# Attention's projections with 128 and 64 channels contracted, high and low parts stacked

## The edit

Weights of the QK, V and output projections are laid out as 128 channels in chunk 0, and in chunk 1 the last 64 channels twice, on partitions 0 to 63 and 64 to 127. The turned rows follow: chunk 0 holds 128 channels, high part and, in a tile of its own, low part; chunk 1 holds the high part of the last 64 channels on partitions 0 to 63 and their low part on 64 to 127. The turned rows of the last 64 channels are therefore written to PSUM twice, the second time by a plain matmul with the identity. A projection of one tile is five matmuls where it was six. The products of chunk 0 that need only high parts (`heads`) of QK are issued ahead of the others (`rests`). The zero padding and its memsets go, but for the low weights of chunk 1.

```diff
-        n1t = [buf(f"n1t_{a}", [128, 2, ROWS], F32R) for a in ("hi", "lo")]
+        n1t, n1t_lo = buf("n1t", [128, 2, ROWS], F32R), buf("n1t_lo", [128, ROWS], F32R)
...
-        att_t = [buf(f"att_t_{a}", [128, 2, ROWS], F32R) for a in ("hi", "lo")]
+        att_t, att_t_lo = buf("att_t", [128, 2, ROWS], F32R), buf("att_t_lo", [128, ROWS], F32R)
...
+        m_both = m_bank[:, 0:2 * ROWS].rearrange("p (c t) -> p c t", c=2)
...
+                def turn_both(src, done):
+
+                    for t in range(2):
+                        pe.transpose(m_both[:, 0, t * T:(t + 1) * T], src[:, t, 0:128], identity[0:T, 0:T])
+                        pe.transpose(m_both[0:C - 128, 1, t * T:(t + 1) * T], src[:, t, 128:C], identity[0:T, 0:T])
+                        mm = pe.matmul(m_both[C - 128:128, 1, t * T:(t + 1) * T], src[:, t, 128:C], identity[0:T, 0:T],
+                                       start=True, stop=True, skip_group_check=True)
+                    mm.then_inc(done, 1)
+
+                def rests(out, x_, low, t, w):
+                    tok = slice(t * T, (t + 1) * T)
+                    pe.matmul(out, low[:, tok], whi[:, 0, w], start=False, stop=False, skip_group_check=True)
+                    pe.matmul(out, x_[:, 1, tok], whi[:, 1, w], start=False, stop=False, skip_group_check=True)
+                    return pe.matmul(out, x_[:, 1, tok], wlo[:, 1, w], start=False, stop=True, skip_group_check=True)
+
+                def heads(out, x_, t, w):
+                    tok = slice(t * T, (t + 1) * T)
+                    pe.matmul(out, x_[:, 0, tok], whi[:, 0, w], start=True, stop=False, skip_group_check=True)
+                    pe.matmul(out, x_[:, 0, tok], wlo[:, 0, w], start=False, stop=False, skip_group_check=True)
...
+                def qk_heads(at):
+                    if at is None:
+                        return
+                    first_image(at, w_ready, 5)
+                    first_image(at, pad_set, 1)
+                    wait(pe, n1hi_done, at, 1, 1)
+                    for t in range(2):
+                        wait(pe, emb_sum[t], at, 1, 2, IMAGES)
+                        heads(q_bank[t][0:T, 0:2 * C], n1t, t, QK)
+
                 def qk(at, t):
...
                     if t == 0:
-                        first_image(at, w_ready, 5)
-                        first_image(at, pad_set, 6)
                         bank_over(pe, at, "N1T")
-                    wait(pe, emb_sum[t], at, 1, 2, IMAGES)
-                    for c in range(2):
-                        mm = split3(pe, q_bank[t][0:T, 0:2 * C], n1t[0][:, c, t * T:(t + 1) * T],
-                                    n1t[1][:, c, t * T:(t + 1) * T], whi[:, c, QK], wlo[:, c, QK], c == 0, c == 1)
-                    mm.then_inc(qk_done[t], 1)
+                    rests(q_bank[t][0:T, 0:2 * C], n1t, n1t_lo, t, QK).then_inc(qk_done[t], 1)
...
                     scores_t(i(6), 3)
 
+                    qk_heads(i(2))
+
                     qk(i(2), 0)
...
-                for w in (whi, wlo, *n1t, *att_t):
-                    dve.memset(w[CH:128].bitcast(F32), 0.0).then_inc(pad_set, 1)
+                dve.memset(wlo[C - 128:128, 1, :].bitcast(F32), 0.0).then_inc(pad_set, 1)
...
                     wait(dve, n1hi_done, at, 1, 1)
-                    dve.tensor_tensor(n1t[1][0:CH].rearrange("p a b -> p (a b)"), m_half,
-                                      n1t[0][0:CH].bitcast(F32).rearrange("p a b -> p (a b)"), ALU.subtract)\
+                    half = slice(C - 128, 128)
+                    dve.tensor_tensor(n1t_lo[:], m_both[:, 0, :], n1t[:, 0, :].bitcast(F32), ALU.subtract)
+                    dve.tensor_tensor(n1t[half, 1, :], m_both[half, 1, :], n1t[half, 1, :].bitcast(F32), ALU.subtract)\
                         .then_inc(m_read, 1)
```

More of the change, by code:

```diff
@@ L270, in attention @@
         p0 = [p[0:T] for p in p0_all]
-        raw = p0_all[0][0:CH].rearrange("p a b -> p (a b)")[:, 0:2 * (4 * C + ALL_E)].rearrange("p (c n) -> p c n", c=2)
+        raw = p0_all[0][:].rearrange("p a b -> p (a b)")[:, 0:2 * (4 * C + ALL_E)].rearrange("p (c n) -> p c n", c=2)
         raw_emb = p0_all[1][:].rearrange("p a b -> p (a b)")[:, 0:KIN * C].rearrange("p (k c) -> p k c", k=KIN)
@@ L433, in _ @@
                 sp.dma_start(raw[:, :, PJ], w_proj).then_inc(const_loaded, 16)
-                sp.dma_start(raw[:, :, RT], w_router).then_inc(const_loaded, 16)
+                sp.dma_start(raw[0:CH, :, RT], w_router).then_inc(const_loaded, 16)
                 sp.dma_start(lower_raw, lower).then_inc(const_loaded, 16)
@@ L576, in n1_turn @@
                     wait(pe, n1_done, at, 1, 1)
-                    turn(n1, n1t_done)
+                    turn_both(n1, n1t_done)
+                def qk_heads(at):
[7 more added lines that the diff above has]
+                        heads(q_bank[t][0:T, 0:2 * C], n1t, t, QK)
                 def qk(at, t):
@@ L596, in v @@
                     for t in range(2):
-                        for c in range(2):
-                            mm = split3(pe, m_rows[:, t, :], n1t[0][:, c, t * T:(t + 1) * T],
-                                        n1t[1][:, c, t * T:(t + 1) * T], whi[:, c, VV], wlo[:, c, VV], c == 0, c == 1)
+                        heads(m_rows[:, t, :], n1t, t, VV)
+                        mm = rests(m_rows[:, t, :], n1t, n1t_lo, t, VV)
                     mm.then_inc(v_done, 1)
@@ L707, in att_turn @@
                     wait(pe, onorm, at, 1, 1)
-                    turn(att, att_tr)
+                    turn_both(att, att_tr)
                 def project(at):
@@ L714, in project @@
                     for t in range(2):
-                        for c in range(2):
-                            mm = split3(pe, m_rows[:, t, :], att_t[0][:, c, t * T:(t + 1) * T],
-                                        att_t[1][:, c, t * T:(t + 1) * T], whi[:, c, PJ], wlo[:, c, PJ], c == 0, c == 1)
+                        heads(m_rows[:, t, :], att_t, t, PJ)
+                        mm = rests(m_rows[:, t, :], att_t, att_t_lo, t, PJ)
                     mm.then_inc(proj_done, 1)
@@ L807, in _ @@
                 for c in range(2):
-                    act.copy(whi[0:CH, c, :], raw[:, c, 0:4 * C]).then_inc(w_ready, 1)
+                    act.copy(whi[:, c, :], raw[:, c, 0:4 * C]).then_inc(w_ready, 1)
                 def normalised(at, n, src, dst, done):
@@ L844, in n1_hi @@
                     wait(act, v_done, at, 1, 0)
-                    act.copy(n1t[0][0:CH].rearrange("p a b -> p (a b)"), m_half).then_inc(n1hi_done, 1)
+                    act.copy(n1t[:], m_both).then_inc(n1hi_done, 1)
                 def values(at):
@@ L911, in att_hi_part @@
                     wait(act, proj_done, at, 1, 0)
-                    act.copy(att_t[0][0:CH].rearrange("p a b -> p (a b)"), m_half).then_inc(att_hi, 1)
+                    act.copy(att_t[:], m_both).then_inc(att_hi, 1)
                 def n2_copy(at):
@@ L969, in _ @@
                 dve.wait_ge(w_ready, 2)
-                for c in range(2):
-                    dve.tensor_tensor(wlo[0:CH, c, :], raw[:, c, 0:4 * C], whi[0:CH, c, :].bitcast(F32), ALU.subtract)\
+                for c, p in enumerate((128, C - 128)):
+                    dve.tensor_tensor(wlo[0:p, c, :], raw[0:p, c, 0:4 * C], whi[0:p, c, :].bitcast(F32), ALU.subtract)\
                         .then_inc(w_ready, 1)
-                dve.tensor_copy(router_w[:], raw[:, :, RT]).then_inc(w_ready, 1)
+                dve.tensor_copy(router_w[:], raw[0:CH, :, RT]).then_inc(w_ready, 1)
                 dve.tensor_copy(plan["lower"][:], lower_raw).then_inc(const_ready, 1)
@@ L985, in _ @@
                 dve.wait_ge(plan_set, PLAN_SET)
-                dve.wait_ge(pad_set, 8)
+                dve.wait_ge(pad_set, 3)
                 def sum_rows(at, t):
@@ L1081, in att_lo @@
                     wait(dve, att_hi, at, 1, 1)
-                    dve.tensor_tensor(att_t[1][0:CH].rearrange("p a b -> p (a b)"), m_half,
-                                      att_t[0][0:CH].bitcast(F32).rearrange("p a b -> p (a b)"), ALU.subtract)\
+                    half = slice(C - 128, 128)
+                    dve.tensor_tensor(att_t_lo[:], m_both[:, 0, :], att_t[:, 0, :].bitcast(F32), ALU.subtract)
+                    dve.tensor_tensor(att_t[half, 1, :], m_both[half, 1, :], att_t[half, 1, :].bitcast(F32), ALU.subtract)\
                         .then_inc(m_read, 1)
@@ L2271 @@
 _DEVICE = [("x", (IMAGES, 128, KIN, ROWS)), ("w_emb", (128, KIN, C)), ("tok_rows", (T, 2, C)), ("pos", (T, 2, C)),
-           ("gamma", (C,)), ("beta", (C,)), ("w_qk", (CH, 2, 2 * C)), ("w_v", (CH, 2, C)), ("w_proj", (CH, 2, C)),
+           ("gamma", (C,)), ("beta", (C,)), ("w_qk", (128, 2, 2 * C)), ("w_v", (128, 2, C)), ("w_proj", (128, 2, C)),
            ("w_router", (CH, 2, ALL_E)), ("b_router", (ALL_E,)), ("turns", (T, 2, 2, CH)),
@@ L2306, in _halves, with _stacked @@
     return np.ascontiguousarray(w.reshape(2, CH, -1).transpose(1, 0, 2))
```

(6 more changed lines are left out.)

## The computation

```python
h = tok(x)                                   # patches @ W + b, class token, positions, layernorm, gamma, beta
h = h + attn(layernorm(h))                   # 12 heads of 16
h = h + moe(layernorm(h))                    # 4 + 4 experts, top-1, capacity

def attn(x, w_qkv, w_proj):
    qkv = einsum('btc,fc->btf', x, w_qkv)    # three of 192x192
    q, k = rope(q), rope(k)
    scores = where(causal, q @ k.T / sqrt(D), min)
    out = softmax(scores) @ v
    return einsum('btc,fc->btf', out, w_proj)
```

## The kernel as it stood

| | |
|---|---|
| Time, median of 3 | 2064.91 us (2059.41 to 2067.20) |
| The profiled execution | 2071.33 us, span 2069.5 us |
| Busy over the span: PE, PEld | 85%, 76% |
| Busy over the span: DVE, ACT, POOL | 72%, 54%, 59% |
| Window 800 to 1100 us: PE, DVE, ACT, POOL busy | 280.46, 265.37, 193.44, 228.80 us |
| Granted TensorE clock in that window | 1.00 |

### Its profile

One profiled execution on the slowest core, in us unless ns is written; L12 is line 12 of the kernel. 1 busy time (PEld: TensorE's weight loads), 2 busy tenths in 40 slices (PEclk: granted clock), 3 DMA queues, 4 the chain that ended last, 5 costly groups with the idle time before them and its releaser, 6 DMA issues. The chain is left out here.

```text
span 2069.5 us, 52707 instructions
## 1 busy us (share of the span) xinstructions
PE 1754.6 (85%) x17731; PEld 1576.4 (76%) x17731; DVE 1494.3 (72%) x3795; ACT 1120.3 (54%) x2261; POOL 1221.7 (59%) x1653
## 2 busy tenths in 40 slices
PE   2689999999999999999999998357889998986874
PEld 2578787778778887888788876247889998976774
DVE  3478888888888888889888974466696664544443
ACT  2256666666666666666666664123456664644433
POOL 3356667777777777777777763401126666543444
PEclk9789999999999999999999995568899999998887
DMA  2345556666666666666666643461223768315350
GB/s 77 111 119 149 143 168 193 183 184 189 195 182 182 190 192 184 183 193 195 185 179 190 195 131 106 148 236 43 61 69 120 252 240 312 127 50 153 62 142 5
DMA packets 156451, 321.62 MB, mean 155 GB/s; under 512 B 40617, under 2 KB 98194, under 8 KB 156204
## 3 DMA queue, kind: packets, MB, share of 16 engines
q1 hardware_dynamic: 130508, 277.68, 44.2%
q0 software_dynamic: 25696, 40.79, 7.5%
HBM read 358.51 MB, written 124.48 MB: 233 GB/s over the span
## 5 line engine op out<-in xcount | busy, mean ns | idle before, releaser
L1062 DVE TENSOR_REDUCE s_row_max<-psum 100x4 f32<-100x800 f32 (+2 forms) x320 | 282.1, 899 | 17.9 <-PE psum L635 16.4
L883 ACT ACTIVATE s_p_k<-psum 100x800 f32<-100x800 f32 (+2 forms) x320 | 240.2, 774 | 79.2 <-PE psum L663 79.2
L1277 POOL TENSOR_TENSOR s_rstd<-s_var_eps,s_minus_half 100x2 f32<-100x2 f32 x192 | 137.2, 715 | 235.2 <-DVE s_var_eps L1007 232.2
L1621 POOL DMA_INDIRECT out_rows<-s_c_y,s_c_idx_out x106 | 107.0, 1009 | 259.6 <-DVE s_c_y L1817 226.5
L177 PE MATMUL psum<-s_wemb_hi,s_x_hi 128*100 128x192 f32 x768 | 205.5, 268 | 36.5 <-DVE s_x_lo L957 34.1
L1312 POOL TENSOR_SCALAR_AFFINE_SELECT s_p_k<-s_p_k 100x400 f32<-100x400 f32 (+2 forms) x320 | 194.1, 617 | 71.1 <-DVE s_xs L994 37.1
L177 PE MATMUL psum<-s_w_hi,s_n1t_hi 128*100 128x384 f32 (+1 forms) x512 | 161.7, 316 | 54.6 <-DVE s_n1t_lo L1026 54.3
L1800 DVE TENSOR_TENSOR s_c_act_lo<-s_c_act,s_c_act_hi 128x512 fp32r<-128x512 f32 x159 | 109.1, 692 | 127.9 <-ACT s_c_act_hi L1775 124.5
L179 PE MATMUL psum<-s_wemb_hi,s_x_lo 128*100 128x192 f32 x768 | 199.8, 260 | 0.0
L178 PE MATMUL psum<-s_wemb_lo,s_x_hi 128*100 128x192 f32 x768 | 199.3, 259 | 0.0
L1706 PE MATMUL psum<-s_c_w,s_c_act_hi 128*128 128x384 f32 x636 | 188.0, 364 | 8.5 <-DVE s_c_y L1817 8.4
(11 more groups left out here) (254 smaller groups left out, 6087.2 us busy)
## 6 DMA issues: line engine op xcount, KB each, us to landing
s_c_w<-w_parts SPq DMA_DIRECT2D x53, 1536.0 KB
s_c_w<-w_parts SPq DMA_DIRECT2D x53, 1152.0 KB
s_x_in<-in_x SPq DMA_DIRECT2D x64, 600.0 KB, 5.7
s_u_w<-w_parts SPq DMA_DIRECT2D x19, 1536.0 KB
s_q_stack<-qk_dram SPq DMA_DIRECT2D x384, 75.0 KB, 2.6
s_k_stack<-qk_dram SPq DMA_DIRECT2D x384, 75.0 KB, 2.6
s_c_rows<-sorted_rows SPq DMA_DIRECT2D x53, 452.0 KB, 3.5
expert_in<-s_packed SPq DMA_DIRECT2D x64, 353.1 KB
```

The lines of the kernel that those rows point to most:

```text
L883: ins = act.activation(dst.rearrange("p (s a) q -> p a s q", a=2), t_banks[:, :, at0:at0 + (b - a) * n].rearrange("p a (s q) -> p a s q", ...
L1062: ins = dve.tensor_reduce(rmax[at.u % 2][:, t, 0:HEADS].rearrange("p (a s) -> p a s", a=2)[:, :, a:b], s_banks[:, :, at0:at0 + (b - a) * n ...
L1277: pool.tensor_tensor(rstd[n][:], var_eps[n][:], half[:], ALU.pow).then_inc(root_done[n], 1)
```

## On the chip

Slower: a run takes 1.9% more time than it did.

The changed kernel took 2101.3 us (median of 4 runs, 2101.06 to 2104.41), the kernel before beside it 2062.16 us. The ratio is 1.0192, with a 95% interval of 1.0164 to 1.022: about 39 us slower.

A forecast was written before the change was run, and what follows sets the result against it. The prediction took the closed loop through VectorE's statistics and GpSimd as the bound: net 0.08 us times 64, some 5 us, plus 4 us at the start less about one, together 8 us faster: 2057 us, range 2038 to 2068.

The forecast's parts named there:

- Four added plain f32 matmuls of 100 columns: TensorE, each step: four matmuls added at 0.17 us each against 0.71 us of matmuls removed, so work stays level.
- The split of VectorE's low-part subtraction in two: VectorE, on the closed loop: splitting the 0.57 us low-part subtraction in two loses about 0.1 us a step.
- TensorE's two waits are not independent: Attention step: VectorE writes the low part, then starts statistics releasing GpSimd; TensorE's waits, 22.6 and 9.7 us, are linked.
- QK without its wait for the low part only lengthens a later wait: TensorE at QK: no longer waiting for the low part, worth some 0.6 us, only lengthens the wait for GpSimd.
- Attention's turn, longer by its plain matmuls, stays on the path: Rival: two added matmuls and second subtraction delay copies, 0.35 us less 0.1 a step, near 2079 us; slower by over 0.5%: 0.12.
- TensorE alone sets the pace: Rival: if TensorE alone set the pace, removed idle time would give near 2012 us; no chance of its own given.
- The start: Before the first image: fewer VectorE memsets ahead of x_lo gain 4 us, about one given back to constants on 128 rows.

## Review

### Why the prediction was wrong

The kernel got 39 us slower (ratio 1.0192, 1.0164 to 1.022) where 8 us faster was forecast, 2057 us in a range of 2038 to 2068. The main cause is that a step of the attention stage (one image, at full clock) takes 19.27 us instead of 18.76: the turns with plain matmuls between their transposes, and the subtractions that begin at partition 64, both delay the statistics of the next image. GpSimd waits for these, ScalarE for GpSimd and TensorE for ScalarE, so that the next step starts later. Each was isolated by a run. Moving the plain matmuls of a turn behind its transposes, with nothing else changed, took 0.26 us off a step (19.27 to 19.01). Letting the second subtractions cover all 128 partitions instead of 64 to 127, on top of that, took off 0.32 us more (19.01 to 18.69); that run puts low parts where high parts belong, so it is a measurement and not a kernel to use. What is left of the change is then 0.07 us a step faster than before. The trace of the changed kernel divides its 0.51 us in much the same way: ScalarE's copy of n1's turned rows starts 0.18 us later in the step, and the statistics another 0.30 us later behind it.

**Four added plain f32 matmuls of 100 columns, put at 0.17 us each, so that TensorE's work stays level.** This is the first step that failed. The estimate came from attention's products of 32 columns, four of which run side by side and together take 0.17 us from start to start. A turn (the rows brought with channels onto partitions) takes 1.22 us where it took 0.34, that is 0.44 us more for each plain matmul: a plain matmul 64 wide holds TensorE 0.31 to 0.32 us, and the transpose ahead of it 0.18 instead of 0.085. Two turns a step add 1.8 us, against 0.71 us removed and 1.2 us of waits to absorb it. By that sum it would just have fitted; the cost came from its place. The turn of n1 now ends 14.56 us after ScalarE's cast of x_hi on the mean, ScalarE waits for it and starts its copy at 14.66 us, where before it went on without idle time at 14.48 us. The trace does not part the price of the matmul from that of changing between the two kinds, but the runs do in part: with all four transposes first, the turn took 0.92 us, and two plain matmuls in a row 0.24 us each. The matmuls alone, 32 wide and added between the transposes of the kernel before, made it 2100.09 us (ratio 1.0147). That the copy onto partitions 64 to 127 is a plain matmul at all would follow from the Trainium skill, TensorEngine Tiling (Array Packing), Restrictions: column tiling disables the transpose mode for FP32 input. No run here shows it; the 64-wide transpose onto partitions 0 to 63 in the same turn ran as one instruction, 0.09 us from start to start.

**The split of VectorE's low-part subtraction in two, put at about 0.1 us.** This is the second. For splitting alone it was right: the kernel before with n1t's subtraction split had steps of 18.82 us, 0.06 more. But in the changed kernel the second half lies on partitions 64 to 127, and then neither it nor the statistics behind it overlaps what goes before: 0.38 and 0.40 us from start to start, 0.78 us for the pair against 0.49 before, and 0.56 over all 128 partitions. The Trainium skill, VectorE: DVE Perf Modes, section "Two Vector instructions with no wait between them", states this as a model: an instruction is held until all earlier ones have finished if its input or output starts in another group of 32 partitions than the last one's in the same memory. The trace agrees: behind a subtraction of 0.37 us the next piece starts after 0.38 and 0.40 us where the start moves to or from partition 64, and after 0.28 us where it does not.

**TensorE's two waits are not independent, as the low part stands on the closed loop through the statistics and GpSimd.** Right. With the statistics ahead of the subtractions (and the plain matmuls last) a step fell from 19.01 to 18.15 us and the kernel took 2028.79 us, ratio 0.9811 to before.

**QK without its wait for the low part only lengthens a later wait.** Right in that it gains nothing. With QK's early products of high parts issued late again the kernel took 2103.34 us and a step 19.28 us, where the changed kernel has 19.27. The later wait is another than the one named: not that for GpSimd's rotated rows, but one ahead of V, for ScalarE's copy of the turned outputs, 0.4 us a step, released by the same statistics.

**Attention's turn, longer by its plain matmuls, stays on the path and ends near 2079 us.** This was named as the way to slower. It has the right operations in the wrong turn. ScalarE's copy of attention's turned rows does start 0.60 us later in the step (6.22 us after the cast of x_hi for 5.62), but by the exponentials for which ScalarE next waits on TensorE this is absorbed (11.76 us in both kernels). It is n1's turn that delays the copy ahead of the subtractions. The size, 0.35 us less 0.1 a step, came from the same 0.17 us a matmul, and the held subtractions were not in it.

**TensorE alone sets the pace, near 2012 us.** This did not come: TensorE still waits 15.5 us in 500, and its early start on QK was worth nothing.

**The start.** Of the zeroing ahead of the first image, 4 us gained before the first x_lo was forecast, less one for the constants; 3.7 us were measured (26.16 to 22.49 us). By the first copy of attention's turned rows it had been lost again (133.7 before, 134.9 after).

### What to carry to other kernels

A stacked operand saves a product, but the copy onto the other partitions has to be priced in the place where it is made: here 0.35 us of products saved in QK stood against 0.9 us more in one turn. On the evidence of these runs, cover the partition range that the neighbours on VectorE cover, or keep operations that start elsewhere off the loop; and issue transposes together and plain f32 matmuls together. Before cutting a busy engine's work, follow its waits once around the step: with the statistics moved ahead of a piece that did not feed them the changed kernel, its plain matmuls last in each turn, went from 2085.72 to 2028.79 us, while starting QK early gained nothing.

### What the runs showed of the hardware that was not expected

- Two subtractions of 200 elements took 0.78 us when the second covered partitions 64 to 127, and 0.56 us when it covered all 128: twice the partitions in less time.
- A plain f32 matmul between transposes slowed the turn beyond its own time: the same six operations took 1.22 us alternating and 0.92 us with the two kinds apart.
- Less work on TensorE did not always give less time. Without the plain matmuls, 27 of 58 steps had a granted clock below full (in the kernel before the first alone), nearly all 0.91 or 0.92 on the mean of the step, and took 19.7 to 20.8 us instead of 19.0. The clock has two levels, 1.2 and 2.4 GHz, so part of such a step ran at the lower. In the same window, 600 to 1100 us, TensorE was busy 458 us there, 467 us in the kernel before and 485 us in the changed one, whose steps were all at full clock from the second read on. What made it fall was not isolated, and the busy time does not order the runs: the kernel before with attention's subtraction split fell too, in 11 of 58 steps, and so did the kernel with the statistics moved ahead, in 2 of 57 steps, with TensorE busy 492 us in that window.
